# Most matmuls of the identity that nothing reads left out, and a new order of the work on all engines

## What was changed

Of the 188 matmuls of `keep_busy`, 128 are left out: 74 of 126 in the first stage and 54 of 62 in the second. What stays are 30 around the first transposes, 14 before the last `mix` of the first attention, 8 at its very end (`idle(LAST)`, in place of 14) and 8 behind the first transposes of the second attention. The lists of all engines are in a new order in all three stages; the work in them is otherwise the same. In the opening of the second attention stage the transposes for the groups At(2) and At(3) of the second layer (`late_transposes`) both come ahead of `fill` of "s" on TensorE.

```diff
                 fill(At(0), "x", 0)
-                idle(At(0))
                 fill(At(0), "q", 0)
                 fill(At(0), "q", 1)
                 fill(At(0), "q", 2)
...
                 scores(At(0), 2)
                 fill(At(1), "q", 3)
                 fill(At(1), "k", 0)
+                mix(At(0), 0, 0)
+                mix(At(0), 0, 1)
+                turn(At(0), 1, 0)
+                scores(At(0), 3)
+                turn(At(0), 1, 1)
                 fill(At(1), "k", 1)
                 fill(At(1), "k", 2)
-                scores(At(0), 3)
-                turn(At(0), 1, 0)
-                mix(At(0), 0, 0)
...
                 fill(At(1), "v", 3)
-                mix(At(0), 3, 0)
+                fill(At(2), "x", 0)
                 mix(At(0), 3, 1)
-                turn(At(1), 0, 0)
-                fill(At(2), "x", 0)
                 project(At(0), 3, 0)
-                turn(At(1), 0, 1)
-                project(At(0), 3, 1)
-                scores(At(1), 2)
                 fill(At(2), "q", 0)
                 fill(At(2), "q", 1)
-                idle(At(1))
+                fill(At(2), "q", 2)
+                fill(At(2), "q", 3)
+                turn(At(1), 0, 1)
+                turn(At(1), 1, 0)
+                fill(At(2), "k", 0)
+                project(At(0), 3, 1)
+                scores(At(1), 3)
                 mix(At(1), 0, 0)
+                turn(At(1), 1, 1)
                 mix(At(1), 0, 1)
...
+                turn(At(2), 0, 1)
                 fill(At(3), "q", 0)
-                turn(At(2), 0, 1)
+                turn(At(2), 1, 0)
+                scores(At(2), 3)
                 fill(At(3), "q", 1)
                 fill(At(3), "q", 2)
                 fill(At(3), "q", 3)
-                scores(At(2), 3)
-                idle(At(2))
-                turn(At(2), 1, 0)
+                turn(At(2), 1, 1)
                 mix(At(2), 0, 0)
+                mix(At(2), 0, 1)
                 fill(At(3), "k", 0)
-                mix(At(2), 0, 1)
-                turn(At(2), 1, 1)
-                turn(At(2), 2, 0)
+                fill(At(3), "k", 1)
                 mix(At(2), 1, 0)
                 mix(At(2), 1, 1)
-                fill(At(3), "k", 1)
                 fill(At(3), "k", 2)
+                turn(At(2), 2, 0)
+                turn(At(2), 2, 1)
+                project(At(2), 1, 0)
...
                 phase_product(At(0), 0)
+                phase_product(At(0), 1)
                 mix(LAST, 0, 0)
+                mix(LAST, 0, 1)
                 turn(LAST, 1, 0)
-                phase_product(At(0), 1)
-                mix(LAST, 0, 1)
-                scores(LAST, 3)
                 turn(LAST, 1, 1)
-                turn(LAST, 2, 0)
                 phase_transposes(At(1))
                 mix(LAST, 1, 0)
                 mix(LAST, 1, 1)
-                keep_busy(nc, spare, ident, 8)
+                turn(LAST, 2, 0)
+                turn(LAST, 2, 1)
                 project(LAST, 1, 0)
                 project(LAST, 1, 1)
                 phase_product(At(1), 0)
-                turn(LAST, 2, 1)
+                phase_product(At(1), 1)
                 mix(LAST, 2, 0)
-                phase_product(At(1), 1)
                 turn(LAST, 3, 0)
+                mix(LAST, 2, 1)
                 turn(LAST, 3, 1)
-                idle(LAST)
-                mix(LAST, 2, 1)
                 mix(LAST, 3, 0)
-                keep_busy(nc, spare, ident, 8)
                 keep_busy(nc, spare, ident, 14)
                 mix(LAST, 3, 1)
                 project(LAST, 3, 0)
                 project(LAST, 3, 1)
-                keep_busy(nc, spare, ident, 14)
+                idle(LAST)
...
 
                 fill(At(0), "x", 0)
-                keep_busy(nc, spare, ident, 6)
-                keep_busy(nc, spare, ident, 8)
                 keep_busy(nc, spare, ident, 8)
                 fill(At(0), "q", 0)
                 fill(At(0), "l", 0)
                 fill(At(0), "k", 0)
-                keep_busy(nc, spare, ident, 8)
+                late_transposes(At(2))
+                late_transposes(At(3))
                 fill(At(0), "s", 0)
-                late_transposes(At(2))
-                keep_busy(nc, spare, ident, 8)
-                keep_busy(nc, spare, ident, 8)
-                keep_busy(nc, spare, ident, 8)
-                keep_busy(nc, spare, ident, 8)
                 scores(At(0), 0, first=True)
-                late_transposes(At(3))
-                fill(At(0), "v", 0)
...
```

The lists of the other engines change in the same way; the opening of the second attention stage on ACT and on DVE:

```diff
 
                 fill(At(0), "x", 0)
                 fill(At(0), "q", 0)
+                w.make_gates(act, gates_made)
+                fill(At(0), "l", 0)
+                phases.high(act, At(2), late_bank[2, 0], late_xT[0])
+                phases.high(act, At(3), late_bank[3, 0], late_xT[1])
                 phases.normalise(act, At(1))
-                fill(At(0), "l", 0)
-                w.make_gates(act, gates_made)
-                phases.high(act, At(2), late_bank[2, 0], late_xT[0])
+                fill(At(0), "g", 0)
+                exps(At(0), 0, 0)
+                exps(At(0), 0, 1)
                 fill(At(0), "s", 0)
                 fill(At(0), "s", 1)
-                phases.high(act, At(3), late_bank[3, 0], late_xT[1])
-                exps(At(0), 0, 0)
-                exps(At(0), 0, 1)
-                fill(At(0), "g", 0)
                 exps(At(0), 1, 0)
                 fill(At(0), "g", 1)
                 phases.square(act, At(2), 0, late_bank[2, 1], squares)
...
                     nc.vector.tensor_scalar(before, before, mv[:, 0:1], rstd[:, 0:1], ALU.subtract, ALU.mult).then_inc(before_finished, 1)
 
+                x_low(At(0))
                 before_statistics()
-                x_pool(At(0))
                 before_aggregate()
                 before_variance()
-                x_low(At(0))
+                x_pool(At(0))
+                before_normalise()
                 latent_v(At(0))
                 latent_k(At(0))
                 keys(At(0))
-                before_normalise()
+                phases.low(dve, At(2), late_bank[2, 0], late_xT[0])
                 latent_mask(At(0), 0)
-                latent_max(At(0), 0)
                 latent_mask(At(0), 1)
-                latent_max(At(0), 1)
-                phases.low(dve, At(2), late_bank[2, 0], late_xT[0])
                 mask_scores(At(0), 0, 0, first=True)
                 mask_scores(At(0), 0, 1, first=True)
+                latent_max(At(0), 0)
+                latent_max(At(0), 1)
+                phases.low(dve, At(3), late_bank[3, 0], late_xT[1])
+                mask_scores(At(0), 1, 0)
                 latent_sum(At(0), 0)
                 latent_sum(At(0), 1)
                 latent_inverse(At(0))
-                inverse(At(0), 0, 0)
-                phases.low(dve, At(3), late_bank[3, 0], late_xT[1])
-                mask_scores(At(0), 1, 0)
                 values(At(0))
                 mask_scores(At(0), 1, 1)
...
```

More of the change, by code:

```diff
@@ L510, in phase_highs @@
                     phases.highs(act)
+                fill(At(0), "x", 0)
                 high(0)
-                fill(At(0), "x", 0)
                 high(1)
@@ L516, in _ @@
                 fill(At(0), "q", 0)
+                fill(At(0), "q", 1)
                 high(3)
-                fill(At(0), "q", 1)
+                fill(At(0), "q", 2)
                 high(4)
-                fill(At(0), "q", 2)
+                fill(At(0), "q", 3)
                 high(5)
-                fill(At(0), "q", 3)
                 high(6)
@@ L721, in _ @@
                 low(4)
+                fill(At(0), "k", 0)
                 low(5)
-                fill(At(0), "k", 0)
+                others.vector(dve)
                 fill(At(0), "k", 1)
+                fill(At(0), "k", 2)
                 low(6)
-                fill(At(0), "k", 2)
                 fill(At(0), "k", 3)
@@ L749, in _ @@
-                fill(At(1), "k", 1)
-                fill(At(1), "k", 2)
                 maximum(At(0), 3, 0)
-                maximum(At(0), 3, 1)
                 inverse(At(0), 2, 0)
                 inverse(At(0), 2, 1)
-                phases.turns_off(dve, 2)
+                fill(At(1), "k", 1)
                 attention_low(At(0), 0, 0)
                 attention_low(At(0), 0, 1)
+                maximum(At(0), 3, 1)
+                fill(At(1), "k", 2)
+                fill(At(1), "k", 3)
@@ L758, in _ @@
+                phases.turns_off(dve, 1)
                 attention_low(At(0), 1, 0)
+                phases.turns_off(dve, 2)
+                inverse(At(0), 3, 0)
                 attention_low(At(0), 1, 1)
-                fill(At(1), "k", 3)
-                fill(At(1), "v", 0)
[L762 to L767, removed]
+                inverse(At(0), 3, 1)
@@ L768, in _ @@
+                maximum(At(1), 0, 0)
+                maximum(At(1), 0, 1)
+                residual(At(0), 0)
+                ffn.scales(dve, 0)
```

(190 more changed lines are left out.)

669 lines of the change are left out of this document (311 added, 358 removed).

## The program it belongs to

```python
x = _layernorm(x + _L0_attn_ref(x, w_qkv, w_out))          # 16 heads of 64, window of 64 keys, softmax
x = _layernorm(x + _L0_ffn_ref(x, theta, phi, ...))        # sqrt((x@cos)**2 + (x@sin)**2)
x = _layernorm(x + _L1_attn_ref(x, wq, wk, wv, ...))       # 16 heads of 16, window of 64, plus 8 gated latent heads
x = _layernorm(x + _L1_ffn_ref(x, w_gate, w_up, w_down))   # FP4-quantised inputs and weights, silu(gate) * up
```

## The kernel as it stood

| What | Value |
|---|---|
| Time, median of 3 runs | 370.67 us (370.43 to 371.09) |
| Time of the profiled execution | 370.82 us |
| Its span, slowest core | 369.1 us |
| TensorE (PE) busy | 348.4 us, 94% |
| VectorE (DVE) busy | 282.6 us, 77% |
| ScalarE (ACT) busy | 250.0 us, 68% |
| GpSimd (POOL) busy | 186.5 us, 51% |
| Granted TensorE clock of the slowest core | 0.995 of full |

### One profiled run, no edit

One profiled execution on the slowest core, in us unless ns is written; L12 is line 12 of the kernel. 1 busy time (PEld: TensorE's weight loads), 2 busy tenths in 40 slices (PEclk: granted clock), 3 DMA queues, 4 the chain that ended last, 5 costly groups with the idle time before them and its releaser, 6 DMA issues. The chain is left out here.

```text
span 369.1 us, 10847 instructions; the slowest of 8 cores (368.0 to 369.1 us)
## 1 busy us (share of the span) xinstructions
PE 348.4 (94%) x4056; PEld 303.3 (82%) x4056; DVE 282.6 (77%) x1067; ACT 250.0 (68%) x794; POOL 186.5 (51%) x230
## 2 busy tenths in 40 slices
PE   8899999999999999998999899999996898999993
PEld 6888987999799988887887787887885688899972
DVE  2498875866895588866376896698899987999883
ACT  3646747675768669783378999899889964244433
POOL 5002346032535433676554478775788733574724
PEclk9999999999999999999999999999999999999998
DMA  6965710300050153000002001020010000000002
GB/s 172 321 191 116 175 65 2 88 3 2 2 115 3 37 136 87 3 2 3 2 0 60 2 13 35 2 60 4 2 37 12 3 2 1 0 2 0 16 28 73
DMA packets 12628, 17.28 MB, mean 47 GB/s; under 512 B 1568, under 2 KB 9760, under 8 KB 12192
## 3 DMA queue, kind: packets, MB, share of 16 engines
q1 hardware_dynamic: 12576, 16.59, 17.3%
HBM read 10.03 MB, written 1.05 MB: 30 GB/s over the span
## 5 line engine op out<-in xcount | busy, mean ns | idle before, releaser
L391 POOL TENSOR_TENSOR a_probs<-a_probs,a_inv 128x512 f32<-128x512 f32 x32 | 35.4, 1116 | 84.2 <-DVE a_inv L669 84.2
L461 ACT ACTIVATE a_probs<-a_scores,a_negmax 128x128 f32<-128x128 f32 x128 | 49.8, 395 | 11.9 <-DVE a_negmax L202 11.9
L1806 ACT ACTIVATE c_probs<-c_scores,c_negmax 128x128 f32<-128x128 f32 x128 | 49.7, 394 | 0.4 <-DVE c_negmax L202 0.3
L1681 POOL TENSOR_TENSOR c_probs<-c_probs,c_inv 128x512 f32<-128x512 f32 x32 | 33.6, 1061 | 11.5 <-DVE c_inv L2003 11.5
L202 DVE CUSTOM_DVE_ANT_0 c_scores<-c_score,masks 128x128 f32<-128x128 f32 x128 | 28.9, 284 | 5.5 <-PE c_score L2465 3.5
L202 DVE CUSTOM_DVE_ANT_0 a_scores<-a_score,masks 128x128 f32<-128x128 f32 x128 | 28.9, 285 | 4.2 <-ACT a_probs L461 2.0
L487 ACT COPY a_probsT<-a_trans 128x512 f32<-128x512 f32 x32 | 18.4, 582 | 9.7 <-PE a_trans L975 7.9
L461 ACT ACTIVATION_READ_ACCUMULATOR a_probs<-a_scores,a_negmax 128x1 f32 x128 | 24.6, 192 | 0.0
L1806 ACT ACTIVATION_READ_ACCUMULATOR c_probs<-c_scores,c_negmax 128x1 f32 x128 | 24.6, 192 | 0.0
L2465 PE MATMUL c_score<-c_kT,c_q 64*64 64x128 f32 x512 | 17.7, 275 | 3.5 <-DVE c_negmax L202 3.5
L3093 PE MATMUL d_down<-d_w,d_hT 128*128 128x256 f32 x84 | 19.4, 381 | 0.9 <-DVE x L3359 0.9
(11 more groups left out here) (316 smaller groups left out, 1237.4 us busy)
## 6 DMA issues: line engine op xcount, KB each, us to landing
a_v_shifted<-a_v SPq DMA_DIRECT2D x6, 512.0 KB, 4.8
a_staged<-L_attn_w_qkv SPq DMA_DIRECT2D x5, 512.0 KB, 11.3
c_v_shifted<-c_v SPq DMA_DIRECT2D x12, 128.0 KB, 2.3
x<-L_attn_x SPq DMA_DIRECT2D x4, 256.0 KB, 9.5
a_staged_o<-L_attn_w_out SPq DMA_DIRECT2D x2, 512.0 KB, 14.0
out<-x SPq DMA_DIRECT2D x8, 128.0 KB, 1.7
d_rows<-L_ffn_w_down SPq DMA_DIRECT2D x1, 704.0 KB, 10.5
d_rows<-L_ffn_w_gate SPq DMA_DIRECT2D x1, 640.0 KB, 6.0
```

The source lines that it names most:

```text
L391: nc.gpsimd.tensor_tensor(e[:], e[:], inv[:, j % 2, k, :].unsqueeze(2).to_broadcast([P, QUAD, 2 * W]), ALU.mult).then_inc(normed, 1)
L461: last = nc.scalar.activation(E[j % 2][k][:, u, :], Sm[k][:, u, :], ACT.Exp, bias=negmax[:, k, u:u + 1], scale=-1.0, accum_out=sums[:, j % ...
L1681: nc.gpsimd.tensor_tensor(e[:], e[:], inv[:, j, k, :].unsqueeze(2).to_broadcast([P, QUAD, 2 * W]), ALU.mult).then_inc(normed, 1)
L1806: last = nc.scalar.activation(E[j][k][:, u, :], Sm[k][:, u, :], ACT.Exp, bias=negmax[:, k, u:u + 1], scale=-1.0, accum_out=sums[:, j, k, u ...
```

## On the chip

Faster: a run takes 2.4% less time than it did.

The change takes 361.56 us in the median of 4 runs (361.12 to 362.35) against 370.71 us before: 9.1 us less, a ratio of 0.9755 with a 95% interval of 0.9735 to 0.9775. In some executions the cores of a die show a lower clock and take longer; every time and ratio here is of the others, which leaves three of five executions for the matmuls left out alone, two of four for the first stage new alone and four of five for the second.

What follows compares the result with a forecast made beforehand. The prediction took TensorE to bound the first attention stage, and ACT and DVE as much later in the second. Its terms, 5.9 + 0.7 + 2.0 - 3.0 = 5.6 us less, gave 365.1 us, between 360 and 371.5 us.

Steps and rivals of the forecast that it cites:

- The price of one matmul, 0.114 us: Matmuls of the identity on TensorE: 32 in 3.66 us of the timeline, so about 0.114 us each.
- 5.9 + 0.7 = 6.6 us: First stage: 52 matmuls out between real products save 5.9 us; 14 becoming 8 at its end save 0.7 us.
- The reason given for it: First attention stage: TensorE, busy for all 20 us of a typical stretch, bounds the kernel; 5.9 us is no longer spent.
- At the start 16 matmuls: Start of the kernel: 16 matmuls go, but the DMA behind them is full, so nothing is won.
- The opening of the second stage was put at 2 us: Second attention's opening: 54 matmuls go, 6.2 us, many only filling waits; 2 us counted as gain.
- The 3 us taken off for the new order elsewhere: Later second stage, bound by ACT and DVE as much: its new order can give some gain back, 3 us.
- the 5.6 us forecast: Whole kernel: the forecast gain, 5.9 + 0.7 + 2.0 - 3.0 = 5.6 us less.
- The clock held where the matmuls left: TensorE's clock was expected to hold: 1.00 was granted even with 1.3 us idle in an 8 us stretch.
- The forecast's way to a slower time: Second attention's opening at lower clock costs about 5 us, new order 3 us: about 373 us; chance of slower 0.21.

## Review

### Why the prediction was right, and which of its terms were not

The prediction was 365.1 us and faster; measured are 361.56 us, inside its range of 360 to 371.5 us.

**The main cause** is two things that gain far more together than apart: matmuls that no longer stand on TensorE, and lists of work in which TensorE and ACT find something to do in their place. With the 128 matmuls left out and the old order kept, the kernel took 2.4 us less; with the new order and the matmuls kept, 2.9 us more; with both, 9.1 us less. The same shows in each stage on core 0, whose clock is 1.000 before and after. From the first scores of the first stage to the second stage it took 149.4 us before, 147.9 us with the matmuls alone left out, 150.6 us with the new order alone and 144.4 us with both. The opening of the second stage, to ACT's first exponential of the local scores, took 16.1, 15.3, 16.8 and 11.8 us. The start gave another 0.8 us, of which 0.6 us is within what kernels with the same first stage differ by; the later part of the second stage gave 0.7 us back, and the rest is within 0.1 us, which sums to 9.7 us (368.2 to 358.5 us).

**The price of one matmul, 0.114 us, held in the new order.** The 58 matmuls that left the middle and end of the first stage were put at 5.9 + 0.7 = 6.6 us. In the new order, leaving them out takes 6.2 us from that stretch. Against the old order the stretch is 5.1 us shorter. With only the first stage changed the kernel took 5.4 us less, so this reaches the end.

**The reason given for it was half of it.** The prediction took TensorE without a wait as proof that it bounds the first stage, so that whatever leaves it is won. But the matmuls of the identity themselves hid the waits: with them gone and the old order kept, 3.9 us of waits, most of them for DVE and GpSimd, appeared inside the stage and 2.0 us at its start, and of 8.4 us of matmuls only 2.1 us was won. In the new order core 0 has no wait in those places. The prediction gave the new order no part in this stage, so that its term came near is in part luck. The Trainium skill, page "Perfetto Trace Analysis", section "Identifying the Most-Contended Engine", says that the busy share of matmuls is no good measure of how near TensorE is to its limit, and names instead the arithmetic done as a share of the peak and the busy share of weight loads. The first half agrees with this case: the busy share is 94% before and after. The share of weight loads would not have helped: matmuls that nothing reads load weights too, and it is 82% before and 81% after.

**At the start 16 matmuls were said to be worth nothing.** That agrees: on core 0 the first scores start at 24.42 us before and at 23.93 us with the matmuls alone left out, and in the new order at 22.99 us with them and 23.57 us without, while kernels with the same first stage differ by 0.6 us there. The DMA is as full as before (1.02 in the stretch from 12 to 20 us).

**The opening of the second stage was put at 2 us and measured 4.4 us.** It was right that 54 matmuls there are partly waits filled (left out alone they are worth 0.8 us), and that the last 32 hold up the transposes and scores. What it left out is ACT. In the old list its latent exponentials, waiting 1.41 us for GpSimd, stand ahead of its first local exponential; the new list puts them behind. With the whole stage new the stretch from the first transposes to that exponential fell from 16.1 to 11.7 us; with TensorE's list alone new it was 16.6 us, with the other lists alone new 15.4 us.

**The 3 us taken off for the new order elsewhere is the step that failed.** The later part of the second stage gives back 0.7 us: from its first to its last local exponential ACT needs 102.6 us before, 103.3 us after and 102.3 to 103.4 us in the other kernels but the two in which only one side's lists of the second stage are new. The third stage is the same within 0.2 us. Of the 5.6 us forecast, 2.3 us more from here and 2.4 us more from the opening, less the 0.7 us by which the first stage with its start fell short (5.9 for 6.6 us), make 9.6 us; core 0 gained 9.7 us and the slowest core 9.1 us.

**The clock held where the matmuls left**, at 1.00 from 100 to 120 and from 174 to 190 us. The forecast's way to a slower time, the lower clock in the opening of the second stage, did not come in the change. It did come when only TensorE's list of that stage was new and ACT was not ready for it: see below.

### What to carry to other kernels

Where an engine shows no wait, look at what it runs: work that nothing reads can stand in front of a wait that shows only when it is gone. Leaving it out and reordering the lists is then one change: here leaving out alone gave 2.4 us less, the new order alone 2.9 us more and both 9.1 us less, so a test of one part says little on the whole. Lists of several engines that were ordered together are also moved together: a new list of TensorE beside old lists of the others, with less work in it, made the kernel 25 us slower.

### What the runs showed of the hardware

When TensorE waited for 7.08 us, its clock fell to the lower of its two levels, 1.2 GHz (0.50 of full), and stayed there for a while with work to do. The kernel with only TensorE's list of the second stage new, its timeline and windows on core 2:

```profile
186.26 1.13 PE L2423 MATMUL c_fill<-c_qT,c_w_gates 128*128 128x256 f32 x4
194.47 2.07 PE L2423 MATMUL c_fill<-c_qT,c_w_gates 128*128 128x256 f32 x4 [7.08 <-ACT c_gate L1829]
```

```profile
188.00:190.00 2.00, 0.00 (x0) 0.00 (x0) 2.00 (x15) 1.99 (x3) 1.86 (x2) 0.97 0.00 0
190.00:192.00 2.00, 0.00 (x0) 0.00 (x0) 1.78 (x7) 2.00 (x9) 1.28 (x3) 0.50 0.00 0
...
198.00:200.00 2.00, 2.00 (x16) 1.38 (x9) 0.93 (x8) 0.54 (x3) 0.00 (x0) 0.50 0.00 0
200.00:202.00 2.00, 2.00 (x16) 1.86 (x15) 0.00 (x0) 2.00 (x8) 0.00 (x0) 0.97 0.00 0
```

After the wait four matmuls of the same form take 2.07 us instead of 1.13 us. TensorE has work again from 194.47 us, and the clock is back, at 0.97, in the stretch from 200 us.

The same program with the same waits can keep its clock on one core and lose it on another. In the change, core 0:

```profile
284.18 0.55 PE L2793 MATMUL c_fill<-ident,d_rows 128*128 128x128 f32 x3 [0.54 <-DVE d_w_l L2807]
284.66 0.65 PE L2500 MATMUL c_tile<-c_probsT,c_v_shifted 128*32 128x64 f32 x32
```

and core 2:

```profile
284.16 0.90 PE L2793 MATMUL c_fill<-ident,d_rows 128*128 128x128 f32 x3 [0.54 <-DVE d_w_l L2807]
284.99 1.08 PE L2500 MATMUL c_tile<-c_probsT,c_v_shifted 128*32 128x64 f32 x32
```

From 276 us up to here the starts of the two agree within 0.03 us; then core 2's matmuls take 0.90 us where core 0's take 0.55 us and 1.08 us where they take 0.65 us, and its output projection begins at 287.60 us, 1.5 us after core 0's. From 284 to 292 us cores 2, 6 and 7 show a mean clock of 0.79 to 0.81, the other five 1.00. Cores 2, 6 and 7 end at 359.6 to 360.1 us and core 0 at 358.5 us. But core 1, with its clock at 1.00 there, ends at 359.7 us, so the time of the slowest core lost no more than some 0.4 us by it, an estimate from these spans. The new order with the matmuls kept has a clock of 0.89 from 284 to 300 us on core 0, so leaving them out some 100 us earlier is not needed to lower it; the kernel before has waits there too and shows 1.00 on its slowest core. The Trainium skill, page "TensorE: Matmul & The Clock Gate", section "What's actually happening", says that the gate looks at the engine's activity on a count of its own that does not start with the kernel. Two cores with equal work and unequal clock agree with that, but no run here shows the count itself.
